# Cross attention: the last key's matmuls and the first turned chunk ahead of the scores and their wait

**Trace summary.** How to read it: one execution, slowest core, us unless ns; L and a number is a source line. 1 busy time by engine, 2 the same in 40 slices (tenths; PEclk the granted TensorE clock), 3 DMA queues, 4 the chain that set the end, 5 groups by cost and what they waited for, 6 DMA issues and landing times.

```text
span 5074.9 us, 135762 instructions
## 1 busy us (share of the span) xinstructions
PE 4584.9 (90%) x46585; PEld 3589.2 (71%) x46585; DVE 3366.0 (66%) x9881; ACT 2158.3 (43%) x5344; POOL 2073.2 (41%) x3072
## 2 busy tenths in 40 slices
PE   7999999989989999895969998778999989988999
PEld 6777777779957777674647776665577768876776
DVE  5777777756546666455558887775488868874443
ACT  3444444422224444341325554432255545543333
POOL 4555555511013333335535555970066654430000
PEclk9999999999979999996979999998799999989999
DMA  2000000060001010000221010003111100006665
GB/s 75 18 18 19 18 18 19 18 176 1 1 13 34 29 33 29 1 0 26 73 75 34 29 33 21 0 0 76 42 34 33 33 22 0 0 0 138 141 145 133
DMA packets 105940, 204.14 MB, mean 40 GB/s; under 512 B 13475, under 2 KB 44579, under 8 KB 104763
## 3 DMA queue, kind: packets, MB, share of 16 engines
q1 hardware_dynamic: 101139, 192.04, 14.5%
q0 software_dynamic: 4608, 9.51, 0.5%
HBM read 187.71 MB, written 23.31 MB: 42 GB/s over the span
## 4 chain that ended last, share of the span: by engine, by line
PE 69%; DVE 12%; issue 9%; ACT 4%; POOL 3%; DVEq 1%; DMA 1%; ACTq 0%; POOLq 0%; SPq 0%
PE psum_banks L581 7%; PE psum_banks L3191 6%; PE psum_banks L3200 6%; PE psum_banks L1713 3%; PE psum_banks L644 3%; PE psum_banks L693 3%; PE psum_banks L700 3%; PE psum_banks L586 3%; PE psum_banks L1748 2%; PE psum_banks L2197 2%; PE psum_banks L2871 2%; PE psum_banks L1689 2%; PE psum_banks L653 2%; ACT scratch L1835 1%; PE psum_banks L2184 1%
## 5 line engine op out<-in xcount | busy, mean ns | idle before, releaser
L816 DVE TENSOR_REDUCE scratch<-psum_banks 128x2 f32<-128x514 f32 x768 | 524.8, 683 | 240.9 <-PE psum_banks L581 237.6
L581 PE MATMUL psum_banks<-scratch 32*128 32x257 f32 x3072 | 593.8, 442 | 57.9 <-DVE scratch L817 53.7
L735 ACT ACTIVATE scratch<-psum_banks 128x512 f32<-128x512 f32 x768 | 458.6, 597 | 385.8 <-PE psum_banks L591 373.2
L586 PE MATMUL psum_banks<-scratch 32*128 32x128 f32 x6144 | 556.5, 297 | 6.9 <-ACT scratch L735 4.7
L581 PEld LDWEIGHTS psum_banks<-scratch 32*128 32x128 f32 x3072 | 272.3, 189 | 291.9 <-DVE scratch L817 164.9
L3200 PEld LDWEIGHTS psum_banks<-w_L_ffn_down,scratch 128*128 128x128 f32 (+1 forms) x2560 | 335.3, 193 | 156.6 <-issue 127.7
L586 PEld LDWEIGHTS psum_banks<-scratch 32*128 32x128 f32 x6144 | 411.1, 186 | 13.9 <-ACT scratch L735 9.7
L3191 PE MATMUL psum_banks<-scratch,w_L_ffn_up 128*128 128x512 f32 (+1 forms) x752 | 382.7, 604 | 9.2 <-DVE scratch L3378 9.2
L3378 DVE TENSOR_TENSOR scratch<-scratch 128x512 f32<-128x512 f32 x304 | 210.3, 692 | 269.5 <-ACT scratch L3244 233.9
L3244 ACT ACTIVATE scratch<-psum_banks 128x512 f32<-128x512 f32 x320 | 190.9, 598 | 432.0 <-PE psum_banks L3191 431.9
L3200 PE MATMUL psum_banks<-w_L_ffn_down,scratch 128*128 128x128 f32 (+1 forms) x2560 | 342.2, 277 | 9.4 <-DVE scratch L3378 9.4
(11 more groups left out here) (504 smaller groups left out, 12458.1 us busy)
## 6 DMA issues: line engine op xcount, KB each, us to landing
scratch<-route_T SPq DMA_DIRECT2D x136, 512.0 KB, 7.5
scratch<-in_ctx SPq DMA_DIRECT2D x99, 514.0 KB, 3.5
scratch<-in_ctx_rows SPq DMA_DIRECT2D x130, 128.0 KB, 2.0
scratch<-route_T SPq DMA_DIRECT2D x8, 1024.0 KB, 9.6
expert_rows<-in_ctx SPq DMA_DIRECT2D x20, 260.0 KB, 11.3
expert_out<-in_ctx SPq DMA_DIRECT2D x8, 512.0 KB, 11.9
scratch<-expert_out SPq DMA_DIRECT2D x8, 512.0 KB, 6.7
scratch<-expert_rows SPq DMA_DIRECT2D x16, 195.0 KB, 2.7
```

Of the source, the lines that this page charges most:

```text
L581: return pe.matmul(S[:, g % 2, :], qbd[q, t.odd, (s // 2) * P:(s // 2 + 1) * P], kT_of[q, t.odd, s // 2, :], start=True, stop=True)
L586: return pe.matmul(W[:, g % 2, c * P:(c + 1) * P], kT_of[q, t.odd, b, c * P:(c + 1) * P], qbd[q, t.odd, b * P:(b + 1) * P], start=(c == 0) ...
L735: act.activation(pT[:, b % 2, 2 * h:2 * h + 2].rearrange("p t c q -> p t (c q)"), W, ACT.Exp).then_inc(exp_ready.sem, 1)
L816: dve.tensor_reduce(parts[:, r.t.odd, 2 * h:2 * h + 2, 0, b], S, X_AXIS, ALU.max, negate=True)
```

**Timings so far.**

- time, median of 3 runs: 5068.16 us
- profiled execution, its time: 5076.65 us
- its span: 5074.9 us
- PE busy: 4584.9 us, 90%
- DVE busy: 3366.0 us, 66%
- ACT busy: 2158.3 us, 43%
- POOL busy: 2073.2 us, 41%
- L581 PE, x3072, busy / idle before it: 593.8 / 57.9 us
- L816 DVE, x768, busy / idle before it: 524.8 / 240.9 us

**Computes.**

```python
q = relu(queries @ Wq + bq); k = relu(keys @ Wk + bk); v = relu(values @ Wv + bv)
q, k, v = split_heads(q), split_heads(k), split_heads(v)          # 16 heads of 8
scores = einsum('bhqd,bhkd->bhqk', q, k) / sqrt(8)                 # 32 queries x 257 keys
attn = softmax(scores, axis=-1)
y = einsum('bhqk,bhkd->bhqd', attn, v)
x = x + relu(y @ Wo + bo)
```

**Modification.** In the row section of each step the last key's matmuls (odd steps) and the first chunk of both turned scores, with the waits they need, stand first. The waits of the scores and both score matmuls follow without a turned score between them, and then the second chunks and the shifts. The number of instructions and what they compute are the same.

```diff
             mine, theirs = 2 * (s % 2), 2 * h
+            if s % 2 == 1:
+                last_key(r, s)
+            if turned:
+                if u == 0:
+                    pe.wait_ge(read.sem, read.at(t + 1, "turned"))
+                pe.wait_ge(exp_ready.sem, exp_ready.at(t, u))
+                turned_scores(t, b, theirs, 0)
+                turned_scores(t, b, theirs + 1, 0)
             if r.own:
                 if s % 4 == 0:
                     pe.wait_ge(q_ready.sem, q_ready.at(r.t, s // 4 + 1))
...
                 pe.wait_ge(max_ready.sem, max_ready.at(r.t, s))
                 scores(r.t, s, mine)
-            if turned:
-                if u == 0:
-                    pe.wait_ge(read.sem, read.at(t + 1, "turned"))
-                pe.wait_ge(exp_ready.sem, exp_ready.at(t, u))
-                turned_scores(t, b, theirs, 0)
-            if r.own:
                 scores(r.t, s, mine + 1).then_inc(scores_written.sem, 1)
             if turned:
-                turned_scores(t, b, theirs + 1, 0)
                 turned_scores(t, b, theirs, 1)
                 turned_scores(t, b, theirs + 1, 1)
                 shift(t, b, theirs)
                 shift(t, b, theirs + 1).then_inc(turned_written.sem, 1)
-            if s % 2 == 1:
-                last_key(r, s)
```

**After the run.** The edit hardly moved the run time (-0.2%).

The kernel after the change takes 5061.21 us (median of 17 runs) beside 5071.37 us for the kernel before (17 runs): a ratio of 0.998, with a 95% interval of 0.9973 to 0.9987. That is 10 us less, 0.2%, where 20 us less were forecast. The profiled execution took 5067.13 us with a span of 5065.3 us, against 5074.9 us before. All ratios here compare fast runs alone: three runs in a far slower state, 7404 to 8433 us, one each of two later kernels and one of the kernel before beside them, are left out.

The account below looks back on a forecast made before the run. TensorE was taken to set the pace where the change acts, its wait for VectorE's maximum being all that could be filled: 170 steps of 0.12 us give 20 us, 5068 - 20 = 5048 us, 8 in 10 between 5010 and 5095.

Parts of the forecast that it names:

- The wait that was to be filled: Cross attentions: TensorE's 53.7 us waiting for VectorE's maximum copy is all the new order can fill; about 0.12 us per waiting step.
- The sum: All three cross attentions: 170 waiting steps, each 0.12 us shorter, give 20 us, so 5068 becomes 5048 us.
- The count of 170: Waiting steps among 768: 53.7 us of wait divided at one cross attention's mean of 0.31 us gives about 170.
- The other steps: Steps without the wait: matmuls sit on different row groups and overlap, so the section lasts as long as before.
- The later scores of odd steps: Odd steps: the last key's matmuls ahead make scores 0.2 to 0.3 us later, mostly absorbed by VectorE, costing almost nothing.
- the opposite case: Delay not absorbed: maximum and copy 0.2 us later in all 384 odd steps, 77 us more, 5145 us; slower by over 0.3%: 0.22.

**Why the prediction was right in direction and twice too large.**

**The wait that was to be filled: right.** The forecast took TensorE's wait for VectorE's maximum, 53.7 us in all, as what the new order can use, and 0.12 us won in each waiting step. In layer 1 the two steps with such a wait, 0 and 2, became shorter by 0.13 and 0.15 us (a step counted with the stretch before it; a round is the eight steps of one tile), and that in each of 28 inner rounds. The whole layer fell from 588.1 to 578.3 us.

**The sum: this step failed.** "170 steps of 0.12 us give 20 us" let what is won in a waiting step of any layer reach the end. In layer 2 it did not, and that is the main cause of the missing half: with the change the kernel became 10 us faster, and none of it came from layer 2. With the new order in layer 2 alone the kernel took 5076.23 us, in layers 1 and 3 alone 5059.36, and before 5072.01. In layer 2 the score wait, TensorE's wait for the maximum, fell from 16.0 to 4.3 us and the wait for the output product rose from 3.7 to 13.9 us. By steps, a round of layer 2 won 0.19 us in step 2 and 0.10 in step 6 and lost 0.18 in step 0 and 0.06 in step 4. A second path runs beside TensorE there, from the projection of the last key's values in step 3 over GpSimd, VectorE's reciprocal and division and ScalarE's copy to the output product of step 0. Its stretch from GpSimd's start to the division is 7.03 us in four different orders. TensorE came to step 0 0.21 us earlier, but the division took 0.75 us instead of 0.67, and the product started 0.15 us later. The row of the output product's wait was there to be read before; the forecast looked only at the wait for the maximum.

The count of 170 was wrong too. It spread layer 2's mean wait of 0.31 us over all layers, but in layer 1 a wait lasted 0.75 us: the rows of the kernel before have 37, 51 and 22 waits in layers 1, 2 and 3, 110 in all, which at 0.12 us would have been 13 us. That layer 1 still won nearly what the mean gave it (9.8 us, where 27.6 us of wait at 0.31 us each and 0.12 us a step make 10.7) is luck: steps 0 and 2 became shorter there in every inner round, also where no wait was counted.

**What layer 2 lost on top.** It got 3 us longer (559.1 to 562.2 us), although its scores, first to last, took 2.7 us less (524.4 to 521.7): the stretch behind them took 35.4 us instead of 29.6. In the profile of the change TensorE's clock fell to 1.2 GHz 9 us behind the layer's last scores, inside its last rounds, and in two more profiles, with the new order in layer 2 alone and with it in even steps alone, 15 us behind them; in the five others, the one with the turned chunk alone ahead among them, it was 20 to 24 us. With the new order in layer 2 alone the clock over all runs was 0.9480 instead of 0.9493, worth some 5 us by the runs of the kernel before (3.6 us for each 0.001). That is not layer 2's alone: in layer 3 the clock fell 12 us behind the last scores in one of two profiles of the unchanged kernel, 24 us in the other. Why it falls earlier is open: the busy share of TensorE in these rounds shows nothing that sets them apart.

The balance from the profiles: layer 1 -9.8, layer 3 -7.0, layer 2 +3.1, the self attention behind it +3.7 us, together -10.0; measured were -10.2. Layer 3's share is the least certain: with the old order there it took 550.3, 550.7 and 547.3 us.

**The other steps: wrong, with little effect.** They were to last as long as before. In fact a step without a wait won too: step 6 of layer 2 fell from 0.849 to 0.753 us, because the turned chunk runs first and the two score matmuls then end together. In layer 2 that is part of the 0.21 us which the output product took back.

**The later scores of odd steps: the size right, absorbed only in part.** Forecast were 0.2 to 0.3 us later and almost no cost. In odd steps without other waits the scores ended 0.927 us after the section's start instead of 0.711, 0.22 us later. With the old order in odd steps, layer 2's round was 15.93 us instead of 16.11, so the new order of the odd steps cost 0.18 us a round there; the 77 us of the opposite case, every odd step paying in full, did not come.

**What was missed: the last key as filler.** The forecast saw its move only as a delay. In front of the first turned chunk of each tile, in step 3, the program waits for VectorE's copies of the transposed maxima and last-key probabilities, and the last key's matmuls run in that wait. With the turned chunk ahead but the key at the end, this wait was 6.1 us in layer 2 instead of 0.3, step 3 started 0.21 to 0.26 us later in all layers, and layer 1's round was 17.08 us long instead of 16.86 (17.16 before). The times of the two halves show it less well, because the clock differed: with the turned chunk alone ahead the ratio was 1.0010 (1.0000 to 1.0020) at a mean clock of 0.9472 (0.9493 before), with the last key alone ahead 0.9984 (0.9976 to 0.9993) at 0.9507 (0.9485 before).

**What to carry to other kernels.**

Before a wait is priced as a gain, list the other waits of the same engine in the same stage, however small: where a second path through other engines ends in one of them, what is won before it is handed back there, and only what is won behind it counts. Count the waits stage by stage too, as a mean of one stage need not hold in the next. Price each stage by itself, and test the change stage by stage. When work is moved ahead of one wait, look at what it waits for itself, and put work that is free of both in front.

**What the runs showed of the hardware.**

VectorE's division in layer 2 (L866, two inputs in SBUF, 128x128) took 0.63 and 0.78 us where GpSimd's sum of two SBUF tiles (L498) had begun 0.24 and 0.10 us earlier, and 0.28 us where it began 0.07 us earlier than GpSimd's, as here in the kernel with only the last key ahead:

```profile
2821.28 0.28 DVE L866 TENSOR_TENSOR scratch<-scratch 128x128 f32<-128x128 f32 x1
2821.35 0.79 POOL L498 TENSOR_TENSOR scratch<-scratch 128x256 f32<-128x256 f32 x1 [0.82 <-ACT scratch L735]
```

In the two slow cases, one in the kernel before and one in the kernel after, the division ended 0.15 and 0.16 us behind GpSimd's instruction (2810.58 behind 2810.43, 2815.50 behind 2815.34). The Trainium skill, SBUF — State Buffer, section "SBUF: two separate sides", says that VectorE with two SBUF inputs and GpSimd reading SBUF share a pair of ports under an exclusive lock, which whichever starts first holds for its whole instruction. The trace agrees in that order of starts and ends. So in these three instructions an engine that the product does not wait for directly made the path to the output product up to 0.5 us shorter or longer, by where it started.

The mean granted clock differed from run to run of one and the same kernel, 0.946 to 0.951 in 32 runs of the kernel before, and the time with it: 5084 us in the one run at 0.946 and 5066 us on average in the seven at 0.951, which is more than the whole effect of the change, so that only many runs, or the trace stage by stage, could tell where it went.
